# Reciprocal sums of two attentions: the widening copy on GpSimd dropped, TensorE reads the reciprocals as broadcasts

### What does this kernel compute?

```python
def _L2_attn_ref(x, w_qkv, w_out, b_out):          # 16 heads of 64, causal
    ...
    sim = jnp.einsum('bhid,bhjd->bhij', q, k)
    sim = sim + rel[None, :, :] * slopes
    sim = jnp.where(causal, mask_value, sim)
    attn = jax.nn.softmax(sim, axis=-1)
    out = jnp.einsum('bhij,bhjd->bhid', attn, v)
    ...

def _L3_attn_ref(x, qkv_w, qkv_b, out_w, out_b, decay_alpha):   # 16 heads of 8
    ...
    logits = logits - alpha[:, None, None] * dist[None]
    attn = jax.nn.softmax(logits, axis=-1)
    out = jnp.einsum('bhqk,bhkd->bhqd', attn, v)
    ...
```

### What does the change do?

In both attentions the GpSimd copy and its wide tile go. The four transposes now read one column of the reciprocals, that of the first head, broadcast to 128 columns, and so fill all 128 rows of bank 7. Four matmuls follow: their weights are the second head's column broadcast to 64 columns, the moving operand is the identity, and they write rows 64 to 127 of bank 7 over the transposes' values. TensorE waits for the reciprocal itself instead of for the copy, and VectorE's next reciprocal waits for TensorE's eight instructions.

```diff
@@ -1170,7 +1170,6 @@
         at_nm = [[arena.f32(2) for _ in range(2)] for _ in range(2)]
         at_sum = [arena.f32_3(4, 2) for _ in range(2)]
         at_rx = arena.f32_3(4, 2)
-        at_rw = arena.f32(8 * at_D)
         at_R = arena.f32(CH)
         at_O = arena.f32(CH)
 
@@ -1315,9 +1314,11 @@
                     taken(l, 2 * q + 1, 2)
                 else:
                     pe.wait_ge(S("at_x"), l * 8 + q)
-                pe.wait_ge(S("at_wide"), l * 8 + (q + 1))
+                pe.wait_ge(S("at_rsum"), l * 8 + (q + 1))
                 for j in range(4):
-                    m = nc.tensor.transpose(PS[:, 7, j * P:(j + 1) * P], ck(at_rw, j, P), ident)
+                    nc.tensor.transpose(PS[:, 7, j * P:(j + 1) * P], at_rx[:, j, 0:1].broadcast_to([P, P]), ident)
+                for j in range(4):
+                    m = nc.tensor.matmul(PS[at_D:P, 7, j * P:(j + 1) * P], at_rx[:, j, 1:2].broadcast_to([P, at_D]), ident, start=True, stop=True, skip_group_check=True)
                 m.then_inc(S("at_r"), 1)
 
             def out_(l, q, end):
@@ -1460,7 +1461,7 @@
             def rsum(l, q):
                 dve.wait_ge(S("at_exp"), l * 64 + 8 * (q + 1))
                 if q >= 1:
-                    dve.wait_ge(S("at_wide"), l * 8 + q)
+                    dve.wait_ge(S("at_r"), l * 8 + q)
                 nc.vector.reciprocal(at_rx, at_sum[q % 2]).then_inc(S("at_rsum"), 1)
 
             def normalise(l, q):
@@ -1508,20 +1509,6 @@
             for u in range(5):
                 logits(0, *at_where(u))
             at_run(dve, step)
-
-        def at_pool(pool):
-            def widen(l, q):
-                pool.wait_ge(S("at_rsum"), l * 8 + (q + 1))
-                if q >= 1:
-                    pool.wait_ge(S("at_r"), l * 8 + q)
-                pool.sem_inc(S("at_widening"), 1)
-                nc.gpsimd.tensor_copy(at_rw.rearrange("p (a b) -> p a b", b=at_D), at_rx.rearrange("p a b -> p (a b)").unsqueeze(2).broadcast_to([P, 8, at_D])).then_inc(S("at_wide"), 1)
-
-            def step(l, c, end):
-                if c % 2 == 0 and c >= 2:
-                    widen(l, c // 2 - 1)
-
-            at_run(pool, step)
 
 
         arena.at = NORM_END
@@ -2062,7 +2049,6 @@
         bi_zero = arena.f32(8)
         bi_idb = arena.bf16(P)
         bi_sum = arena.f32_3(4, 2)
-        bi_sw = arena.f32(8 * 64)
         bi_q32, bi_k32 = z_xc, z_sq
 
 
@@ -2247,9 +2233,11 @@
 
             def inverse(r):
 
-                pe.wait_ge(S("bi_wide"), r + 1)
+                pe.wait_ge(S("bi_rs"), r + 1)
                 for b in range(4):
-                    m = nc.tensor.transpose(PS[:, 7, b * P:(b + 1) * P], ck(bi_sw, b, P), ident)
+                    nc.tensor.transpose(PS[:, 7, b * P:(b + 1) * P], bi_sum[:, b, 0:1].broadcast_to([P, P]), ident)
+                for b in range(4):
+                    m = nc.tensor.matmul(PS[64:P, 7, b * P:(b + 1) * P], bi_sum[:, b, 1:2].broadcast_to([P, 64]), ident, start=True, stop=True, skip_group_check=True)
                 m.then_inc(S("bi_iv"), 1)
 
             def project(r, j):
@@ -2455,7 +2443,7 @@
             def reciprocals(r):
                 dve.wait_ge(S("bi_sm"), r + 1)
                 if not isinstance(r, int) or r >= 1:
-                    dve.wait_ge(S("bi_wide"), r + 0)
+                    dve.wait_ge(S("bi_iv"), r + 0)
                 nc.vector.tensor_reduce(bi_sum, PS[:, 7].rearrange("p (b h g f) -> p b h g f", b=4, h=2, g=2)[:, :, :, :, bi_D], AX.X, ALU.add).then_inc(S("bi_ss"), 1)
                 dve.wait_ge(S("bi_ss"), r + 1)
                 nc.vector.reciprocal(bi_sum, bi_sum).then_inc(S("bi_rs"), 1)
@@ -2494,13 +2482,6 @@
                     m = nc.gpsimd.tensor_tensor(ck(bi_aI[p], x, P), ident, bi_a[p][:, x:x + 1].broadcast_to([P, P]), ALU.mult)
                 m.then_inc(S("bi_ai"), 1)
 
-            def widen(r):
-                pool.wait_ge(S("bi_rs"), r + 1)
-                if not isinstance(r, int) or r >= 1:
-                    pool.wait_ge(S("bi_iv"), r + 0)
-                pool.sem_inc(S("bi_widening"), 1)
-                nc.gpsimd.tensor_copy(bi_sw.rearrange("p (a b) -> p a b", b=64), bi_sum.rearrange("p a b -> p (a b)").unsqueeze(2).broadcast_to([P, 8, 64])).then_inc(S("bi_wide"), 1)
-
             def normalise(r):
                 pool.wait_ge(S("bi_rk"), r + 1)
                 if not isinstance(r, int) or r >= 1:
@@ -2544,7 +2525,6 @@
                     q, f = (j + 2) // 4 % 2, pair + (j + 2) // 8
                     slopes(f * 2 + q, q)
                 if dn:
-                    widen(r - 1)
                     pool.wait_ge(S("bi_xa"), r + 0)
                     normalise(r - 1)
                 if ahead:
@@ -2586,7 +2565,7 @@
             pass
 
         PARTS = {(1, "a"): (tt_sp, tt_pe, tt_act, tt_dve, tt_pool), (1, "f"): (mo_sp, mo_pe, mo_act, mo_dve, none),
-                 (2, "a"): (at_sp, at_pe, at_act, at_dve, at_pool), (3, "a"): (bi_sp, bi_pe, bi_act, bi_dve, bi_pool),
+                 (2, "a"): (at_sp, at_pe, at_act, at_dve, none), (3, "a"): (bi_sp, bi_pe, bi_act, bi_dve, bi_pool),
                  (0, "a"): (rw_sp, rw_pe, rw_act, rw_dve, none), (0, "f"): (lf_sp, lf_pe, lf_act, lf_dve, lf_pool),
                  (2, "f"): (tf_sp(2), tf_pe(2), tf_act(2), tf_dve(2), none), (3, "f"): (tf_sp(3), tf_pe(3), tf_act(3), tf_dve(3), none)}
```

### What does the profiler show before the change?

How to read it: one execution, slowest core, us unless ns; L and a number is a source line. 1 busy time by engine, 2 the same in 40 slices (tenths; PEclk the granted TensorE clock), 3 DMA queues, 4 the chain that set the end, 5 groups by cost and what they waited for, 6 DMA issues and landing times.

```text
span 4428.5 us, 113349 instructions
## 1 busy us (share of the span) xinstructions
PE 3915.2 (88%) x46366; PEld 2158.4 (49%) x46462; DVE 3103.5 (70%) x5185; ACT 2556.6 (58%) x3768; POOL 1247.7 (28%) x1082
## 2 busy tenths in 40 slices
PE   3789999999999999867778999999997599999997
PEld 1365555555555555535553555555553233333333
DVE  7788888888888888645414666666664677777772
ACT  5456666666666667552224555555553276767774
POOL 0366656655566566310000000000000011111220
PEclk7899999999999999965578999999998699999998
DMA  0222222222222222201000000000000300000000
GB/s 18 71 67 75 69 65 80 71 72 74 65 76 72 68 76 68 55 10 24 21 9 17 3 4 4 4 2 4 4 1 26 100 19 20 19 20 19 19 2 15
DMA packets 85355, 166.74 MB, mean 38 GB/s; under 512 B 23336, under 2 KB 37336, under 8 KB 83568
## 3 DMA queue, kind: packets, MB, share of 16 engines
q1 hardware_dynamic: 84816, 159.13, 13.8%
HBM read 40.60 MB, written 8.52 MB: 11 GB/s over the span
## 4 chain that ended last, share of the span: by engine, by line
PE 46%; issue 19%; POOL 15%; DVE 12%; ACT 5%; DMA 1%; SPq 1%; POOLq 0%; DVEq 0%; ACTq 0%
POOL arena L987 7%; POOL arena L991 6%; PE banks L1287 6%; PE banks L2237 5%; PE banks L1270 4%; PE banks L1258 4%; ACT arena L2373 2%; PE banks L522 2%; PE banks L2195 2%; PE banks L2211 2%; PE banks L1306 1%; DVE arena L861 1%; DVE arena L1438 1%; PE banks L2215 1%; PE banks L605 1%
## 5 line engine op out<-in xcount | busy, mean ns | idle before, releaser
L2447 DVE TENSOR_REDUCE arena<-banks 128x2 f32<-128x1024 f32 x512 | 614.2, 1223 | 248.6 <-PE banks L2202 140.4
L2373 ACT ACTIVATE arena<-banks 128x1024 f32<-128x1024 f32 x512 | 522.8, 1025 | 252.7 <-PE banks L2218 134.2
L987 POOL TENSOR_TENSOR arena<-arena 128x512 f32<-128x512 f32 x384 | 424.5, 1127 | 637.4 <-DVE arena L870 629.8
L991 POOL TENSOR_TENSOR arena<-arena 128x1024 f32<-128x1024 f32 x192 | 533.1, 2776 | 15.1
L1438 DVE CUSTOM_DVE_ANT_0 arena<-arena,banks 128x512 f32<-128x512 f32 (+3 forms) x640 | 361.9, 603 | 202.6 <-issue 201.3
L1381 ACT ACTIVATE arena<-banks 128x512 f32<-128x512 f32 (+3 forms) x320 | 170.2, 532 | 401.7 <-PE banks L1270 401.0
L522 PE MATMUL banks<-arena 128*128 128x512 f32 x768 | 366.7, 622 | 30.8 <-issue 15.0
L2237 PE MATMUL banks<-arena 128*32 128x256 f32 x4096 | 334.4, 393 | 14.2 <-issue 8.7
L1518 POOL COPY arena<-arena 128x512 f32<-128x512 f32 x32 | 19.6, 613 | 1123.5 <-DVE arena L1464 1123.5
L1373 ACT ACTIVATE arena<-arena 128x128 f32<-128x128 f32 (+15 forms) x256 | 328.6, 1285 | 11.3 <-DVE arena L1450 6.3
L1258 PE MATMUL banks<-arena 64*128 64x512 f32 (+3 forms) x1280 | 322.3, 581 | 5.1 <-issue 3.8
(11 more groups left out here) (433 smaller groups left out, 7384.3 us busy)
## 6 DMA issues: line engine op xcount, KB each, us to landing
arena<-arena SPq DMA_DIRECT2D x768, 64.0 KB
arena<-arena SPq DMA_DIRECT2D x96, 384.0 KB, 3.6
arena<-arena SPq DMA_DIRECT2D x96, 128.0 KB, 3.4
arena<-in_lf_wqkv SPq DMA_DIRECT2D x6, 1024.0 KB, 6.0
arena<-features_k SPq DMA_DIRECT2D x32, 128.0 KB
arena<-arena SPq DMA_DIRECT2D x8, 512.0 KB
arena<-features_q SPq DMA_DIRECT2D x16, 216.0 KB
arena<-in_lf_wqkv SPq DMA_DIRECT2D x6, 512.0 KB, 3.8
```

The costliest lines, as they stand in the source:

```text
L987: nc.gpsimd.tensor_tensor(r[:, :, e * H2:(e + 1) * H2], q[:, j, :, (1 - e) * H2:(2 - e) * H2], s[:, j, 1, e * H2:(e + 1) * H2].unsqueeze(1 ...
L991: nc.gpsimd.tensor_tensor(a, a, lf_rb, ALU.add).then_inc(S("lf_rot" + x), 1)
L2373: nc.scalar.activation(bi_PT[n % 4], PS[:, 2 * bi_slot("S", n):2 * bi_slot("S", n) + 2].rearrange("p a b -> p (a b)"), ACT.Exp).then_inc(S ...
L2447: nc.vector.tensor_reduce(bi_max[j % 2][:, t, :, c], PS[:, 2 * slot:2 * slot + 2], AX.X, ALU.max).then_inc(S("bi_mx"), 1)
```

### How fast was the old version?

| | |
|---|---|
| time, median of 3 | 4433.44 us (4430.25 to 4434.88) |
| the profiled execution: its own time, and its span | 4430.25 us, 4428.5 us |
| TensorE matmul busy, share of the span | 3915.2 us, 88% |
| VectorE, ScalarE, GpSimd busy | 3103.5, 2556.6, 1247.7 us |
| causal attention, about | 2400 to 3360 us from the start |
| decay attention, about | 3540 to 4380 us from the start |
| copy to 128x512 on GpSimd, L1518 | x32, 613 ns each |
| copy to 128x512 on GpSimd, L2502 | x32, 609 ns each |
| transposes of the reciprocals, L1320 and L2252 | x128 each, 19.3 and 21.0 us busy |

### What was predicted before the run?

It took TensorE to bound both attentions and summed 57 - 16.6 - 0.7 - 9 to +31 to +38 us, the upper end if little is absorbed. It put +36, so 4469 us, with 4450 to 4486 in 8 cases of 10.

### Faster or slower?

Change in run time: +1.3%.

| | before | after |
|---|---|---|
| time, median of 4 | 4434.16 us (4430.25 to 4442.27) | 4489.04 us (4485.52 to 4492.56) |
| ratio, with its 95% interval | | 1.0126 (1.0111 to 1.014) |
| span of the profiled execution | 4428.5 us | 4486.9 us |
| TensorE matmul busy | 3915.2 us | 3978.9 us |
| GpSimd busy | 1247.7 us | 1208.7 us |

The kernel became slower by 1.26%, 56 us (49 to 62).

A forecast was written before the change was run, and what follows sets the result against it.

The forecast's parts named there:

- the direction: Whole kernel: the change makes it slower, by 36 us, with a chance of 93%; the same 4%, faster 3%.
- TensorE as the bound: Both attentions: TensorE sets the pace, busy 940 of 960 us in the causal and 793 of 840 in the decay.
- The price of the matmuls, 0.89 us a round: Both attentions, 32 rounds each: four added matmuls priced like the 128x128 value projections, 28.5 us each, 57 us in all.
- The wait that comes back, 16.6 us: Decay attention: the transposes' listed wait for GpSimd, 16.6 us, nearly all goes once the copy is removed.
- the forecast of next to nothing: Causal attention: transposes waited only 0.2 us for the copy, so nothing returns but perhaps 0.7 us behind the last round.
- The 9 us that idle time was to absorb: Both attentions: TensorE's other idle time, about 50 us, absorbs about 5 us in the causal and 4 in the decay.
- the matmuls would fall wholly into time in which TensorE waited anyway: Both attentions: only the 17 us of waits would show, so the kernel ends faster at 4416 us; chance 3%.

### Why the direction was right and the size too small

**The cause of the slowdown.** The time went to TensorE, which is the limit in both attentions. Each of the 64 rounds now has four more fp32 matmuls on it, and they hold it for 1.02 us, 65 us in all. The GpSimd copy that they replace, 0.61 us a round, ran on an engine with slack. With the four matmuls left out and the copy gone, the kernel took 4429.87 us beside 4436.47 for the one before; with them it is at 1.0126 of before. So the matmuls cost about 62 us (1.0126 - 0.9985 = 1.41% of 4434), and the missing copy gave back 3 to 11 us. That is the measured +56.

**TensorE as the bound: right.** It was busy 915.6 of 927.7 us in the causal rounds and 780.9 of 820.0 in the decay rounds. Both stretches grew by 29 us, with VectorE's and ScalarE's work unchanged.

**The price of the matmuls, 0.89 us a round: too small, measured 1.02.** The forecast took the time of four matmuls of 128x128 from the chain of waits. Eight records 0.109 us apart are 0.87 us, so the pace was right. What it left out are the steps at a change of weight width. In the kernel after, the first 64-column matmul starts 0.203 us behind the last transpose and not 0.109, and its second record another 0.159 behind it. The step from the last record of the group to the 64-row score matmuls, 0.203 us, is no addition: in the kernel before it stood behind the transposes. With the added matmuls widened to 128 columns both extra steps vanished, and transposes and matmuls together held TensorE for 1.42 us instead of 1.54. The Trainium skill, TensorEngine Tiling (Array Packing), Key Properties, says that changing the tiling mode drains TensorE. The trace agrees in that the starts at the change from 128 to 64 columns lie 0.09 us further apart than elsewhere. This term was 64 x 0.13 = 8 us short.

**The wait that comes back, 16.6 us: wrong, it was about 5.** The forecast took the sum over the transposes' line as TensorE time. That sum has two entries, weight loads and matmuls. The list of waits in the kernel before tells them apart (engine and line, released by, us in all, how often, longest):

```profile
PEld banks L2252 <- POOL arena L2502: 11.4, 23, 1.5
PE banks L2252 <- POOL arena L2502: 5.2, 15, 1.3
```

The two entries lie over each other, as one round of the kernel before shows (idle time in brackets):

```profile
3736.06 0.42 PEld L2252 LDWEIGHTS banks<-consts,arena 128*128 128x128 f32 x4 [0.57 <-POOL arena L2502]
3736.07 0.66 PE L2252 MATMUL banks<-consts,arena 128*128 128x128 f32 x4 [0.28 <-POOL arena L2502]
```

Both waits end together. In the first half of the 0.57 us matmuls issued earlier were still running, and the other half is the 0.28 us of the matmul's own wait. Over all rounds 6.2 of the 11.4 us lie under running matmuls, and the other 5.2 are the same time as the 5.2 of the matmuls, counted twice. Only 5.2 us were a TensorE with nothing to do. With the matmuls left out, the decay rounds shrank from 820.0 to 814.4 us; with the copy kept beside the matmuls they grew from 849.3 to 854.1, at the same granted clock. Both say about 5 us, where 16.6 and 16.7 us of waiting are listed. This term was 11 us too large. In the causal attention the forecast of next to nothing was right.

**The 9 us that idle time was to absorb: wrong, 2.3 us were.** In 31 causal rounds the matmuls hold TensorE for 31.5 us, and the rounds grew by 29.2, so 2.3 us were absorbed of the 5 forecast there. In the decay rounds, with 4 forecast, nothing was: TensorE's idle time fell by 3.8 us, which is no more than the copy's wait. The reason given was that VectorE and ScalarE would work ahead during the extra matmuls. They can do so only a little, as what they work on next is made by the matmuls behind the added ones. The chain of waits in the kernel before, in a causal round (start, us, what):

```profile
2482.29 0.08 DVE arena L1438
2482.37 0.50 issue
...
2482.91 0.68 DVE arena L1438 x3
2483.59 0.61 DVE arena L1457
2484.20 0.04 issue
2484.25 1.10 PE banks L1270 x8
```

The same round in the kernel after, where the lines are L1439, L1458 and L1269:

```profile
2486.28 0.68 DVE arena L1439 x3
2486.95 0.60 DVE arena L1458
2487.55 1.00 issue
2488.55 0.05 DVE arena L1439
...
2489.36 0.69 DVE arena L1458
2490.05 0.04 issue
2490.10 0.66 PE banks L1269 x4
```

Before, VectorE ends its copy at 2484.20 and TensorE's next transposes start at once. After, VectorE is done at 2487.55 and stands for 1.00 us. The chain calls this time "issue"; in the kernel's code VectorE's next instruction waits there for the score matmuls, which stand behind the inserted ones and run from 2488.00 to 2488.49. TensorE then waits for VectorE at 2490.10. In this round the short wait moved one step on instead of being filled.

**A term that the forecast did not have: the clock in the decay rounds.** With the matmuls left out the decay rounds took 814.4 us, with them 849.3. That is 34.9 us more, where the matmuls hold TensorE for 31.6. The other 3.3 us arose around the two places where TensorE stands idle for 3.6 to 4.7 us. The kernel after spent 13.7 us at the lower of the two clock levels there, the one without the matmuls 10.2, and the one before 6.8; and it has one wait of 2.0 us for ScalarE there that the other two lack. That these two make up the 3.3 us is likely but not shown, and part of it may be chance: decay rounds with the code of the kernel before, in the run with the change in the causal attention alone, also had 13.7 us at the lower level and took 1.2 us longer. So it is luck that both attentions grew by 29 us: the causal one grew by 31.5 - 2.3, the decay one by 31.6 - 5.6 + 3.3.

**The sum.** Forecast: 57 - 17 - 9 = 31, put at 36. As measured over 31 rounds of each attention: 63.1 us of matmuls, 5.6 back from the copy, 2.3 absorbed and 3.3 at the slow places, which is 58.5. The spans of the profiled executions differ by 58.4 us, and the times by 56 (49 to 62). Against the forecast the matmuls were 8 us dearer, the wait gave back 11 less and 7 less were absorbed. All three errors pushed the same way, which is why the range missed though the direction and the bound were right.

**The rivals that fell.** Reading one column as a broadcast, and waiting for VectorE directly, cost nothing that shows: with the transposes alone in that form they held TensorE for 0.53 us a causal round, as before, and the kernel took 4429.87 us beside 4436.47. That the matmuls would fall wholly into time in which TensorE waited anyway, so that the kernel would come to 4416 us, fell with the first numbers: the causal rounds had 12.1 us of idle time, and the matmuls ask for 31.5. The number of instructions isn't the price either: eight matmuls of 64 columns that wrote the two halves of the bank in turn, sixteen records instead of twelve, took 4457.94 us, 34 us less than the change, as two halves ran side by side and the group held TensorE for 1.03 us. The Trainium skill, TensorE: Matmul & The Clock Gate, Part 3: Packing small matmuls, says that matmuls on different tiles of the array run concurrently and start about 4 ns apart. The trace agrees that they run concurrently, but has the starts of a pair 7 ns apart and not 4. With the change made in the causal attention alone the kernel took 4468.11 us, +31.5, so each attention bears about half of the 56.

**Left open.** The times of the runs have intervals of 4 to 9 us to either side, so the copy's 5 us rest on the stretches of the traces, each of one execution. Widening the added matmuls moved the time by less than its interval, so the price of the width change rests on the records and on the causal rounds, which became 3.9 us shorter. The kernel with copy and matmuls is 12 us above the one after, with an interval of 2 to 21. Of the 9.7 us between their profiled executions 4.8 are the decay rounds and 3.0 lie behind the last round, where the granted clock was 0.78 against 0.85; why the clock differed was not found. Nor was it found what TensorE waits for in the two long idle times of the decay attention.

### What carries over to other kernels?

A copy on an idle engine is cheaper than a few matmuls on the engine that sets the pace: count what the change adds to the bound engine first, and multiply by the rounds. Of a wait at TensorE take only the idle time of its matmuls as what can come back: what is listed for weight loads either lies under matmuls that are still running or is the same idle time once more. Small idle times of a busy engine in a loop with another one are hardly room for more work, as the other engine's input lies behind the inserted work. And if half-width matmuls have to be added, they are best put in pairs on different column halves, in one block.

### What did the runs show of the hardware that was not expected?

- A change of weight width between neighbouring matmuls shows as a step: 0.203 us between the starts of a 128-column transpose and a 64-column matmul, then 0.159 us, where it is 0.109 elsewhere in the group. With 128 columns throughout it is 0.109 to 0.112.
- An fp32 matmul of 128 moving columns costs as much with 64 columns of weights as with 128 (records 0.109 and 0.112 us apart); a transpose of the same size leaves one record and takes half the time.
- Sixteen fp32 records on alternating column halves took 1.03 us, hardly more than eight on one half (1.02 us).
